# Decoder layer on one core: the gate chain in two halves, and the FFN weights turned in two joints

### What is the reference?

```python
x = x + _L0_attn_ref(_layernorm(x), ...)       # Mamba (x + y @ out_proj), then the MLP: a * silu(g) @ fc2
q, k, v = _layernorm(x), ctx, ctx
ig, fg = gate rows of concat([q, k, v])         # 4 heads, 256 steps
cs = cumsum(log_sigmoid(fg))
log_D = cs - shifted cs + ig, lower triangle; max_log_D = max over the row
D = exp(log_D - max_log_D)
C = (q k' / 8) * D
h = C / (max(|sum C|, exp(-max_log_D)) + 1e-8) @ v ; layer norm per head ; * (1 + out_w)
x = x + h
gate, up = fp4_linear(_layernorm(x), w_gate), fp4_linear(_layernorm(x), w_up)
x = x + fp4_linear(silu(gate) * up, w_down)     # 704 wide, blocks of 16 quantised
```

### What was edited?

The chain becomes a class `GateChain` that works on half the rows. The first half (batches 0 to 3) is spread over the last steps of `front`, and its pieces are stored and the first two batches' rows loaded there. The second half (batches 4 to 7) is spread over mixer steps 0 to 4. The weights of gate and up (six groups) are turned at the end of `front`, those of down (six more, in three pairs) in the joint of mixer and FFN. Two units of weights are quantised in step MLP + 6, so that the last is done one step earlier. The keys of batches 0 and 1 are loaded in `front` into a free part of `xs`, and the mixer reads q from `xnT` in place. The block `gates` is gone; the barrier stays. Sync's loads are unrolled.

```diff
+KEYS_AT = T * XH * (XD + 1) + 2 * 2 * S + C * D
...
-        together(gates, mixer_and_ffn)
+        together(mixer_and_ffn)
...
+class GateChain:
+    ROWS = B // 2 * XH
+    LOGS_AT, SHIFTED_AT, SUMS_AT, PIECES_AT, LAST_AT = 15, 16, 18, 24, 25
+    def __init__(self, m, part, take):
+        self.m, self.rows = m, slice(part * self.ROWS, (part + 1) * self.ROWS)
...
+        sems = m.plain(f"gt_dve{part} gt_act{part} gt_pe{part}")
+        self.dve, self.act, self.pe = (sems[f"gt_{n}{part}"] for n in ("dve", "act", "pe"))
+    def start(self, dve):
+        softplus_start(dve, self.dve, self.fg, self.work, -1.0)
+    def logs(self, dve):
+        n = softplus_finish(dve, self.dve, self.act, self.lf, self.work, -1.0)
+        assert n == self.LOGS_AT
+        dve.wait_ge(self.dve, n)
+        dve.tensor_tensor(self.shifted, self.ig, self.lf, ALU.add).then_inc(self.dve, 1)
+    def sums(self, dve, lf_ps, shifted_ps):
+        dve.wait_ge(self.pe, 1)
+        dve.tensor_tensor_scan(self.cs, self.m.run_ones[0:self.ROWS, :], lf_ps, 0.0, ALU.mult, ALU.add)\
+           .then_inc(self.dve, 1)
+        dve.wait_ge(self.dve, self.SHIFTED_AT + 1)
+        dve.wait_ge(self.pe, 2)
+        dve.scalar_tensor_tensor(self.aT, self.cs, -1.0, shifted_ps, ALU.mult, ALU.add).then_inc(self.dve, 1)
+    def maxima(self, dve):
+        at = self.SUMS_AT
+        dve.wait_ge(self.dve, at)
+        dve.tensor_tensor_scan(self.R, self.aT, self.aT, -3e38, ALU.max, ALU.max).then_inc(self.dve, 1)
+        dve.wait_ge(self.dve, at + 1)
+        dve.tensor_copy(self.pieces[:, 0, :], self.R).then_inc(self.dve, 1)
+        dve.wait_ge(self.dve, at + 2)
+        dve.tensor_tensor(self.rest[:, 0, :], self.R, self.pieces[:, 0, :], ALU.subtract).then_inc(self.dve, 1)
+        dve.wait_ge(self.dve, at + 3)
+        dve.tensor_copy(self.pieces[:, 1, :], self.rest[:, 0, :]).then_inc(self.dve, 1)
+        dve.wait_ge(self.dve, at + 4)
+        dve.tensor_tensor(self.rest[:, 1, :], self.rest[:, 0, :], self.pieces[:, 1, :], ALU.subtract)\
+           .then_inc(self.dve, 1)
+        dve.wait_ge(self.dve, at + 5)
+        dve.tensor_copy(self.pieces[:, 2, :], self.rest[:, 1, :]).then_inc(self.dve, 1)
+        dve.tensor_tensor(self.nm, self.cs, self.R, ALU.add).then_inc(self.dve, 1)
+    def a_tokens(self, dve, ps):
+        dve.wait_ge(self.pe, 3)
+        return dve.tensor_copy(self.a_tok, ps.rearrange("p (c r) -> p c r", c=C))
+    def nm_tokens(self, dve, ps):
+        dve.wait_ge(self.pe, 4)
+        return dve.tensor_scalar(self.nm_tok, ps.rearrange("p (c r) -> p c r", c=C), 1e-8, None, ALU.add)
+    def exp_logs(self, act):
+        act.wait_ge(self.dve, 2)
+        act.activation(self.work[1], self.work[0], ACT.Exp, scale=-1.0).then_inc(self.act, 1)
+    def exp_nm(self, act):
+        act.wait_ge(self.dve, self.LAST_AT)
+        act.activation(self.nm, self.nm, ACT.Exp, scale=-1.0).then_inc(self.act, 1)
+    def turn_logs(self, pe, lf_ps, shifted_ps):
+        pe.wait_ge(self.dve, self.LOGS_AT)
+        for c in range(C):
+            last = pe.transpose(lf_ps[:, c * P:(c + 1) * P], self.lf[:, c, :], self.m.ident[:])
+        last.then_inc(self.pe, 1)
+        pe.wait_ge(self.dve, self.SHIFTED_AT)
+        for c in range(C):
+            last = pe.transpose(shifted_ps[:, c * P:(c + 1) * P], self.shifted[:, c, :], self.m.ident[:])
+        last.then_inc(self.pe, 1)
+    def turn_a(self, pe, ps):
+        pe.wait_ge(self.dve, self.SUMS_AT)
+        for c in range(C):
+            last = pe.transpose(ps[:, c * self.ROWS:(c + 1) * self.ROWS], self.aT[:, c * P:(c + 1) * P],
+                                self.m.ident[0:self.ROWS, 0:self.ROWS])
+        last.then_inc(self.pe, 1)
+    def turn_nm(self, pe, ps):
+        pe.wait_ge(self.act, 2)
+        for c in range(C):
+            last = pe.transpose(ps[:, c * self.ROWS:(c + 1) * self.ROWS], self.nm[:, c * P:(c + 1) * P],
+                                self.m.ident[0:self.ROWS, 0:self.ROWS])
+        last.then_inc(self.pe, 1)
+    def store(self, sp):
+        sp.wait_ge(self.dve, self.PIECES_AT)
+        sp.dma_start(self.m.rows_dram[self.rows, :, :], self.pieces).then_inc(self.m.max_stored, 16)
...
+    UNITS = {MLP + 1 + u: [u] for u in range(5)} | {MLP + 6: [5, 6], MLP + 7: [7]}
+    over_dead_x, over_dead_bc = carver(xF_all), carver(bc)
+    chain = GateChain(m, 0, lambda name, shape: (over_dead_bc if shape[0] == P else over_dead_x)(name, shape))
+    FIRST_HALF = bank[1][0:chain.ROWS, 0:S], bank[0][0:chain.ROWS, 0:S]
+    TOKENS = bank[0][:, 0:C * chain.ROWS], bank[1][:, 0:C * chain.ROWS]
...
+        mixer_in = m.counts["mlstm"]
+        for b in range(2):
+            sp.dma_start(m.keys[:, b, :, :], m.a["ctxT"][:, :, b * S:(b + 1) * S]).then_inc(mixer_in[f"in{b}"], 16)
+        chain.store(sp)
+        sp.wait_ge(m.max_stored, 16)
+        sp.wait_ge(s["filled"], 2)
+        for b in range(2):
+            load_rows(sp, m, b).then_inc(mixer_in[f"r_in{b}"], 16)
...
+        def turn_weights(n):
+            if n == 0:
+                pe.wait_ge(g["wq_step"], Quantiser.STEPS * (B - 1))
+                pe.wait_ge(g["hid_ready"], PAIRS * B)
+            after(pe, m.w_saved, n - 1)
+            for k, src in enumerate(groups[n][0]):
+                last = pe.transpose(bank[2 + n % 2][0:src.shape[1], k * P:(k + 1) * P], src, m.ident[:])
+            last.then_inc(m.w_turned, 1)
...
             on(fc1, k - MLP, 3)
             on(fc2, k - MLP - 1)
+            if k == MLP + 7:
+                pe.wait_ge(g["hid_ready"], PAIRS * B)
+                chain.turn_logs(pe, *FIRST_HALF)
+            if k == MLP + 8:
+                turn_weights(0)
+                turn_weights(1)
+            if k == MLP + 9:
+                turn_weights(2)
+                turn_weights(3)
             on(turn_q, k - MLP - 2)
+            if k == MLP + 9:
+                turn_weights(4)
+            if k == MLP + 10:
+                turn_weights(5)
             on(gates, k - MLP - 3)
+            if k == MLP + 8:
+                chain.turn_a(pe, TOKENS[0])
+                chain.turn_nm(pe, TOKENS[1])
...
+        def save_weights(n):
+            dst = groups[n][1]
+            act.wait_ge(m.w_turned, n + 1)
+            act.activation(dst, bank[2 + n % 2][0:dst.shape[0], 0:dst.shape[1]], ACT.Copy).then_inc(m.w_saved, 1)
...
+            if k == MLP + 7:
+                chain.exp_logs(act)
+            if k == MLP + 8:
+                chain.exp_nm(act)
+                save_weights(0)
+                save_weights(1)
+            if k == MLP + 9:
+                save_weights(2)
+                save_weights(3)
             on(turned_q, k - MLP - 2)
-        act.activation(ve[:, 0, :], m.minus_half[:, 0:C], ACT.Exp)
+            if k == MLP + 9:
+                save_weights(4)
+            if k == MLP + 10:
+                save_weights(5)
...
+            units = UNITS.get(k, [])
+            two = len(units) == 2
             on(hidden, k - MLP, 0)
-            on(quantise, k - MLP - 1, 0, 3)
+            if units:
+                quantise(units[0], 0, 5 if two else 3)
             on(center_sum, 2 * (k - MLP - 2))
             on(center_sum, 2 * (k - MLP - 2) + 1)
             on(hidden, k - MLP, 1)
             on(center, 2 * (k - MLP - 2))
             on(center, 2 * (k - MLP - 2) + 1)
-            on(quantise, k - MLP - 1, 3, 5)
+            if units:
+                quantise(units[0], 5 if two else 3, 9 if two else 5)
             on(inputs, b)
             on(outputs, b - 1, 0)
             on(weights, b, 0)
@@ -1287,134 +1469,28 @@
             if b == 4:
                 ctx_last()
             on(hidden, k - MLP, 2)
-            on(quantise, k - MLP - 1, 5, 7)
+            if units:
+                quantise(units[-1], 0 if two else 5, 5 if two else 7)
             on(hidden, k - MLP, 3)
-            on(quantise, k - MLP - 1, 7, 9)
+            if units:
+                quantise(units[-1], 5 if two else 7, 9)
+            if k == MLP + 7:
+                chain.logs(dve)
             on(residual, k - MLP - 1)
+            if k == MLP + 7:
+                chain.sums(dve, *FIRST_HALF)
             on(gate_rows, k - MLP - 3)
             on(norm, k - MLP - 1)
-def gates(m):
...
-        for n in range(BETWEEN):
-            turn(n)
-        keep_warm(pe, m, 4)
-        pe.wait_ge(s["gt_dve"], m.lf_at)
-        for c in range(C):
-            last = pe.transpose(bank[1][0:ROWS, c * P:(c + 1) * P], lf[:, c * ROWS:(c + 1) * ROWS], m.ident[:])
-        last.then_inc(s["gt_pe"], 1)
-        pe.wait_ge(s["gt_dve"], m.lf_at + 1)
-        for c in range(C):
-            last = pe.transpose(bank[0][0:ROWS, c * P:(c + 1) * P], shifted[:, c * ROWS:(c + 1) * ROWS], m.ident[:])
-        last.then_inc(s["gt_pe"], 1)
-        for n in range(BETWEEN, len(groups)):
-            turn(n)
...
+            if k == MLP + 6:
+                dve.wait_ge(g["gates_saved"], B // 2)
+                chain.start(dve)
```

(153 more changed lines are left out.)

### What did one profiled run look like?

One profiled execution on the slowest core, in us unless ns is written; L12 is line 12 of the kernel. 1 busy time (PEld: TensorE's weight loads), 2 busy tenths in 40 slices (PEclk: granted clock), 3 DMA queues, 4 the chain that ended last, 5 costly groups with the idle time before them and its releaser, 6 DMA issues. The chain is left out here.

```text
span 612.0 us, 9401 instructions
## 1 busy us (share of the span) xinstructions
PE 567.1 (93%) x2991; PEld 461.4 (75%) x2991; DVE 440.9 (72%) x963; ACT 269.2 (44%) x564; POOL 144.6 (24%) x209
## 2 busy tenths in 40 slices
PE   6989989999999899999999998789967899999995
PEld 5767657788888788888888887668854577777774
DVE  6985797399897134675564456527787999999994
ACT  2656778776786431221111110435432444545431
POOL 4120010145453310111011101004766222122200
PEclk9989999799999999999999999769987899999999
DMA  8300001000000380000000000212200000000000
GB/s 280 137 1 25 28 17 55 4 24 6 6 4 2 141 207 1 1 1 1 0 2 0 1 1 0 73 48 94 70 2 0 1 18 18 9 17 17 17 18 26
DMA packets 22529, 21.00 MB, mean 34 GB/s; under 512 B 12120, under 2 KB 20696, under 8 KB 22104
## 3 DMA queue, kind: packets, MB, share of 16 engines
q1 hardware_dynamic: 22008, 20.41, 10.4%
q10 hardware_dynamic: 480, 0.07, 0.1%
HBM read 16.04 MB, written 2.34 MB: 30 GB/s over the span
## 5 line engine op out<-in xcount | busy, mean ns | idle before, releaser
L787 PE MATMUL ps<-xnT,w_fc 128*128 128x256 f32 x512 | 112.8, 380 | 0.0
L787 PEld LDWEIGHTS ps<-xnT,w_fc 128*128 128x128 f32 x512 | 96.5, 190 | 12.7
L1575 PE MATMUL ps<-w_fc,scores 128*128 128x352 f32 x256 | 84.3, 485 | 4.3 <-ACT scores L1641 4.3
L1575 PEld LDWEIGHTS ps<-w_fc,scores 128*128 128x128 f32 x256 | 49.7, 199 | 32.4 <-ACT scores L1641 5.4
L1005 ACT ACTIVATE xs<-ps 128x512 f32<-128x512 f32 x32 | 19.1, 597 | 95.8 <-PE ps L787 75.7
L1101 DVE SCALAR_TENSOR_TENSOR fold<-xpad,conv_w,fold 128x256 f32<-128x256 f32 x120 | 50.9, 482 | 2.4 <-ACT fold L907 1.6
L1593 PE MATMUL ps<-u_res,hT 128*128 128x256 f32 x192 | 44.2, 380 | 3.8 <-DVE scores L1743 2.8
L1593 PEld LDWEIGHTS ps<-u_res,hT 128*128 128x128 f32 x192 | 36.3, 190 | 11.3 <-issue 3.0
L670 PE MATMUL ps<-xnT,fold 128*128 128x256 f32 x160 | 37.7, 381 | 1.6 <-ACT xpad L901 0.9
L670 PEld LDWEIGHTS ps<-xnT,fold 128*128 128x128 f32 x160 | 29.5, 190 | 8.8 <-issue 3.2
L1199 DVE TENSOR_TENSOR fold<-ps,xs 128x512 f32<-128x512 f32 x16 | 11.1, 691 | 30.2 <-ACT xs L1005 30.2
(11 more groups left out here) (266 smaller groups left out, 1196.9 us busy)
## 6 DMA issues: line engine op xcount, KB each, us to landing
zs<-in_ffn_w SPq DMA_DIRECT2D x1, 2112.0 KB, 11.2
x_res<-in_x SPq DMA_DIRECT2D x8, 256.0 KB, 7.9
w_fc<-in_w_fc SPq DMA_DIRECT2D x1, 2048.0 KB, 10.3
xnT<-in_ctxT SPq DMA_DIRECT2D x8, 256.0 KB, 3.1
xs<-in_ctx SPq DMA_DIRECT2D x16, 128.0 KB, 2.9
zs<-in_ctxT SPq DMA_DIRECT2D x8, 256.0 KB, 3.3
zs<-xnT SPq DMA_DIRECT2D x8, 256.0 KB, 3.4
out<-scores SPq DMA_DIRECT2D x16, 128.0 KB, 1.7
```

The costliest lines, as they stand in the source:

```text
L787: last = pe.matmul(bank[half + r][:, i * S:(i + 1) * S], m.w_fc1[:, kk, col:col + P], m.xnT[:, b, kk * S:(kk + 1) * S], start=(kk == 0), s ...
L1575: last = pe.matmul(bank[1 + j][:, 0:HALF], xT[:, p, k * P:(k + 1) * P], m.w_gu[:, k, j * HALF:(j + 1) * HALF], start=(k == 0), stop=(k == ...
```

### How long did it take before?

| what | value |
|---|---|
| median of 3 runs | 616.18 us |
| the profiled execution's own time | 613.72 us |
| its span | 612.0 us |
| TensorE matmul busy | 567.1 us (93%) |
| VectorE busy | 440.9 us (72%) |
| ScalarE busy | 269.2 us (44%) |
| mean granted TensorE clock | 0.961 of full |

### What happened to the run time?

Change in run time: -1.6%.

The changed kernel takes 605.06 us, median of 4 runs (602.32 to 607.09), against 614.62 us (4 runs, 613.03 to 617.16) for the kernel before. The ratio is 0.9842, with a 95% interval of 0.9801 to 0.9883: faster by about 9.6 us. The forecast was a gain of 6.7 us.

What follows compares the result with a forecast made beforehand. The prediction took the serial chain from the last fc2 through layer norm, gates, scans and DRAM to the first mixer matmul as the bound: 616.2 - 11.9 + 2.0 + 2.8 + 0.4 = 609.5 us, range 605 to 614.5.

Steps and rivals of the forecast that it cites:

- what is given back: Losses set against the 11.9 us removed, in three places: 2.0 us tail, 2.8 us mixer, 0.4 us joint to the FFN.
- The mixer's term: Mixer steps: chain of batches 4 to 7 shares VectorE; maxima, token copies and waits delay by about 2.8 us.
- Removed, 11.9 us: From 388.08 to 399.96 us: goes away, as batches 0 to 3 have their chain done beside the last fc2.
- Tail: End of the MLP: turning 22 weight tiles and saving them, half of it in gaps, costs about 2 us.
- The price of 4.25 us for 22 transposes: Tail: TensorE's turning of 22 weight tiles, between turn_q and gates, priced at 4.25 us from the old profile.
- The order that was to do the harm: Tail: gate_rows(5), ahead of norm(7), waits for ScalarE's weight saves ahead of the last q; about 2 us later.
- Joint with the FFN, 0.4 us: Between mixer and FFN: down weights turned and saved in TensorE's waits, costing 0.4 us.
- The way to slower: Each added piece its own wait: 6 us in tail, 2 in each of mixer steps 1 to 4; about 618 us.

### Why the time came out below the forecast

The main cause of the gain is what the prediction named: half of the gate chain left the stretch in which nothing else could run. From the last fc2 matmul to the first mixer matmul the kernel took 21.58 us before and 7.80 us after. Filling the same stretch of the old kernel with dummy transposes, with no work moved, left it at 20.91 us, so neither the clock nor an idle TensorE made it long; the chain and its trip through DRAM did. The wrong part is what is given back: the forecast had 5.2 us (2.0 in the tail, 2.8 in the mixer, 0.4 in the joint to the FFN), and the stages show 1.4 net. Forecast were 609.5 us, with a range of 605 to 614.5; measured were 605.06 us, at the very edge, and a gain of 9.6 us for 6.7. Nearly all of the difference is the tail, forecast at 2.0 us lost and measured at 1.6 gained. The mixer's term came out near its forecast only because two misses in it cancel.

Below, args(b) is the first mixer matmul of batch b, and mixer step b runs from args(b) to args(b+1).

- **Removed, 11.9 us: right.** From the barrier's first instruction to the first mixer matmul it took 11.9 us before (388.04 to 399.96) and 0.2 us after (389.79 to 389.98), so 11.7 us went away.
- **Tail (from the last fc2 to the barrier) later by 2 us through turning and saving the gate and up weights there: wrong, sign and all.** From the last fc2 matmul to the barrier it went from 9.7 to 7.6 us, against 0.4 us more between the last fc1 and the last fc2 for the turn of the logs. With the weight turning left out, that tail, up to the first mixer matmul, took 7.64 us instead of 7.80, so 22 transposes and six saves cost 0.2 us, net of the clock (0.90 granted in the tail without them, 1.00 with). They run while VectorE and GpSimd work on the last norm, which sets the path. The price of 4.25 us for 22 transposes was also read from a stretch that ran mostly at half the clock; here the 22 were busy for 3.15 us (four groups, 1.04 + 0.98 + 0.60 + 0.53). The order that was to do the harm, gate_rows(5) ahead of norm(7) on VectorE, was there, but it ended at 384.86 us and the norm's rstd came at 385.18. The tail grew shorter by 2.05 us, for two reasons. The granted clock was 1.00 instead of 0.64; filling the old kernel's tail with dummy transposes raised it to 0.82 and was worth 1.2 us. And the last unit of FFN weights, quantised one step earlier, no longer stood ahead of the last residual: norm(7) starts 2.67 us behind the end of fc2 instead of 3.17. No run has this second edit alone, so its 0.5 us are read from the order of the lines and not shown by themselves, and 0.3 us are not parted. The lines of the kernel before, its last quantiser operation, the residual and norm(7):

```profile
378.35 0.71 DVE L341 SCALAR_TENSOR_TENSOR zs<-zs 128x528 f32<-128x528 f32 x1
...
378.97 0.74 DVE L1207 TENSOR_TENSOR x_res<-x_res,ps 128x256 f32<-128x256 f32 x2
...
381.92 0.73 DVE L1236 TENSOR_SCALAR xs<-x_res,q_mv,q_rstd 128x256 f32<-128x256 f32 x2 [1.07 <-POOL q_rstd L598]
```

- **Mixer delayed by 2.8 us by the second half of the chain: the net was 3.5, made of two terms of other sizes, so that the nearness is luck.** The forecast had no term for the clock. Not foreseen was that mixer steps 0 and 1 would run at the full clock: args(0) to args(2) took 10.56 us instead of 13.25. With the old kernel's idle stretches filled it fell to 9.69, and with the changed kernel's weight turning left out it rose to 13.84, so this term is the clock at the mixer's start. Under-sized was the second half. With it left out the steps from args(0) to args(4) took 21.6 us instead of 28.65: it costs 7.0 us, not 2.8. About 0.9 are in step 1, 1.5 in step 2 and 1.75 in step 3, at the full clock. In the trace VectorE's maxima and token copy stand ahead of the weights that TensorE waits for in step 2 (the copy at 405.03 us, the matmul at 405.35 after a wait of 1.28), and in step 3 the nm tokens do; no run parts the pieces of step 2. The other 2.9 are the clock, 0.77 granted in step 2 and 0.86 in step 3: with TensorE's waits in these two steps filled by dummy transposes they took 15.21 us, against 18.09 and 18.27 in the two profiles of the changed kernel, but the step behind them then ran at 0.78 and took 7.56 us for 5.96.
- **Joint with the FFN, 0.4 us: nothing was lost there.** args(4) to the FFN's first output took 66.84 us for 67.16, and the rest 119.59 for 119.72.
- **The way to slower** supposed that each added piece becomes a wait of its own, 6 us in the tail and 8 in the steps. The tail gave none; for the steps it was nearer than the forecast's 2.8, with 7.0 us, though 2.9 of these are the clock.

From the first to the last fc1 matmul both kernels took 165.5 us, but in the same code before that the profiled run of the changed kernel was 3.4 us slower. The clock granted there was 0.95 up to the first fc1 against 0.97, and the start of the first fc1 matmul varies from 196.1 to 201.1 us over the eight profiles, all with the same code up to it. The timed runs contain such variation too (602.3 to 607.1 us for the changed kernel), and a sum of stages is the better measure of each term.

The granted clock is 1.00 (2.4 GHz) or 0.50 (1.2 GHz) in windows that lie between two changes of it, and a mean of the two in the others. The Trainium skill, in "TensorE: Matmul & The Clock Gate", section "What's actually happening", says that a gate passes only a part of the clock's pulses, by how busy TensorE has been of late; these runs agree, as dummy transposes alone took mixer steps 0 and 1 from 0.50 and 0.83 to 1.00.

### What carries over to other kernels?

When a serial chain stands between two dense phases, look for what part of it the next phase's first step really needs: here four batches of eight were enough, and 11.7 us went away. Work that TensorE must do anyway can go into its idle gaps at the end of a phase: here it cost 0.2 us, the next phase started at the full clock, and the sum that priced it at a part of its own duration got the sign wrong. And work put on VectorE between the stages of a tight pipeline can cost more than its length: here the half chain cost 4.2 us of delay, and 2.9 us more in a fall of the clock that followed the wait it made on TensorE.

### What did the runs show of the hardware that was not expected?

A wait of TensorE of about 1.3 us in mixer step 2 (from args(2) to args(3)), in a stretch where it was otherwise busy, was followed by about 6.8 us at half the clock in both profiles of the changed kernel (0.50 granted from 405.7 to 412.5 us in the first), and again in the changed kernel without the weight turning. These are lines of the first profile: the end of VectorE's maxima and its token copy, then TensorE's wait, and pairs of matmuls of one shape that take 0.41, 0.54 and 0.63 us:

```profile
404.69 0.41 DVE L411 TENSOR_TENSOR nm<-cs,R 16x256 f32<-16x256 f32 x1
...
405.03 0.17 DVE L415 COPY a_tok<-ps 128x32 f32<-128x32 f32 x1
...
405.35 0.41 PE L1636 MATMUL ps<-xs,zs 128*128 128x65 f32 x2 [1.28 <-DVE a_tok L415]
...
405.59 0.54 PE L1637 MATMUL ps<-xs,zs 128*128 128x65 f32 x2
...
405.93 0.63 PE L1638 MATMUL ps<-xs 128*128 128x65 f32 x2
```

The wait in the second profile of the changed kernel:

```profile
403.75 0.54 PE L1636 MATMUL ps<-xs,zs 128*128 128x65 f32 x2 [1.28 <-DVE a_tok L415]
```

And in the kernel without the weight turning, where 0.50 was granted from 407.1 to 413.9 us:

```profile
406.64 0.41 PE L1617 MATMUL ps<-xs,zs 128*128 128x65 f32 x2 [1.27 <-DVE a_tok L415]
```

The same wait, 1.27 us, in the kernel whose second nm Exp stands one step earlier brought no fall:

```profile
400.74 0.41 PE L1636 MATMUL ps<-xs,zs 128*128 128x65 f32 x2 [1.27 <-DVE a_tok L415]
...
401.43 0.39 PE L1636 MATMUL ps<-xs,zs 128*128 128x65 f32 x2
```

And filling this wait and the next one moved the fall to the step behind them. So in four profiles a gap of this length was followed three times by a fall, which cost 2.9 us in the first profile, and once by none. What decides between the two isn't shown, and nothing in the profile before the change told of it.
